# Output bias on GpSimd in phase two, other forms of routing steps on VectorE, and an earlier schedule of gathers

## The edit

In phase two GpSimd adds the output bias to `f_all` ahead of time (slot 3 of the step before), and VectorE adds the attention output in one operation. On VectorE the gap of the two best logits is no longer taken for each item but once in the tables, and ScalarE's exponential of it comes after its pads; `either` is a maximum reduction instead of a sum of two operands; `picked` is one operation instead of two. In phase three the four gathers of an item move from slots 0, 1, 2, 3 of one step to slot 3 of the step before (two), slot 0 and slot 2.

```diff
-NTOP, NPLACE = 6, 7
+NTOP, NPLACE = 5, 7
...
-        mx = sb("mx", [P, 2, 8])
+        mx_all = sb("mx_all", [P, NT, 8])
...
             dve.wait_ge(o3_ps, i.v + 1)
-            if i.phase == 2:
-                dve.wait_ge(biased, i.v - 2 * B + 1)
+            if i.phase > 0:
+                dve.wait_ge(biased, i.v - B + 1)
...
+            mx = mx_all[:, bass.ds(2 * i.b, 2)]
...
-                gap = gap_all[:, bass.ds(2 * i.b, 2)]
-                nc.vector.tensor_tensor(gap, mx[:, :, 1], mx[:, :, 0], ALU.subtract).then_inc(top, 1)
...
-                nc.vector.tensor_tensor(either[:], onehot[:, :, 0], onehot[:, :, 1], ALU.add).then_inc(placed, 1)
+                nc.vector.tensor_reduce(either[:], onehot[:].rearrange("p t r e -> p t e r"), AX.X, ALU.max)\
+                  .then_inc(placed, 1)
...
-                for t in range(2):
-                    m = nc.vector.tensor_tensor(picked[:, t], onehot[:, t],
-                                                places[:, t:t + 1].to_broadcast([P, TOP, E]), ALU.mult)
-                m.then_inc(placed, 1)
+                nc.vector.tensor_tensor(picked[:], onehot[:], places[:].unsqueeze(2).to_broadcast([P, 2, TOP, E]),
+                                        ALU.mult).then_inc(placed, 1)
...
-            if k == 3 and nxt and nxt.phase == 2:
+            if k == 3 and nxt and nxt.phase > 0:
                 pool_bias(nxt)
-            nxt3 = item(step, 3) if step_phase(step) == 2 else None
-            if nxt3:
-                pool_fetch(nxt3, k)
+            if step_phase(step) == 2:
+                d, pieces = {0: (3, (2,)), 1: (3, ()), 2: (3, (3,)), 3: (4, (0, 1))}[k]
+                if step[0] == step[3] - 3 and d == 3:
+                    pieces = range(pieces[-1] + 1) if k == 0 else pieces
+                for n in pieces:
+                    if item(step, d):
+                        pool_fetch(item(step, d), n)
...
-        NTABLE_JOBS, NTABLE = 18, 26
+        NTABLE_JOBS, NTABLE = 18, 27
...
             assert n[0] == NTABLE_JOBS
+            step(nc.vector.tensor_tensor(gap_all[:], mx_all[:, :, 1], mx_all[:, :, 0], ALU.subtract))
...
-            act.wait_ge(top, NTOP * B)
+            act.wait_ge(table, NTABLE_JOBS + 1)
             nc.scalar.activation(gap_all[:], gap_all[:], ACT.Exp).then_inc(gate_a, 1)
...
-            act_gap()
             act.wait_ge(table, NTABLE_JOBS)
             pads(act, range(E // 2, E))
+            act_gap()
             act_jobs()
```

## What the kernel has to compute

```python
# phase one
x = x + LN(attn(LN(x), w_qkv, w_out) + b_out)
# phases two and three work on f, which starts as LN(x)
for l in range(2):
    f = f + attn(ln(f, ln1[l]), wq[l], wk[l], wv[l], wo[l], ...) + bo[l]
    h = ln(f, ln2[l])
    logits = (h if l == 0 else h.mean(axis=1)) @ gate_w[l] + gate_b[l]
    vals, idx = top_k(logits, 2)
    w = softmax(vals)                      # two weights
    f = f + sum_r w[r] * ffn[l, idx[r]](h) # gelu(h @ w1 + b1) @ w2 + b2
x = x + LN(f)
```

## The kernel as it stood

| | |
|---|---|
| median of 3 runs | 1174.61 us (1172.34 to 1177.23) |
| profiled execution | 1179.62 us, span 1177.6 us |
| TensorE matmul, busy | 1025.1 us (87%) |
| VectorE, busy | 920.7 us (78%) |
| ScalarE, busy | 780.4 us (66%) |
| GpSimd, busy | 701.0 us (60%) |
| mean granted TensorE clock | 0.961 |

### One profiled run, no edit

One profiled execution on the slowest core, in us unless ns is written; L12 is line 12 of the kernel. 1 busy time (PEld: TensorE's weight loads), 2 busy tenths in 40 slices (PEclk: granted clock), 3 DMA queues, 4 the chain that ended last, 5 costly groups with the idle time before them and its releaser, 6 DMA issues. The chain is left out here.

```text
span 1177.6 us, 34922 instructions
## 1 busy us (share of the span) xinstructions
PE 1025.1 (87%) x10453; PEld 796.5 (68%) x10453; DVE 920.7 (78%) x2712; ACT 780.4 (66%) x1908; POOL 701.0 (60%) x1034
## 2 busy tenths in 40 slices
PE   1799999999999999998199998288898998989996
PEld 0567676676676766665199998166666665768986
DVE  4679999999989999997647665378898888856675
ACT  1577777777787777775078886167677776755564
POOL 3356666666667888886623332677787786533332
PEclk9999999999999999999589999699999999989999
DMA  5343122221212222221122222244222222100000
GB/s 147 101 113 83 51 56 54 53 56 52 54 51 61 65 66 65 64 68 34 54 62 69 66 70 74 65 126 124 70 63 65 59 65 53 48 2 15 19 19 22
DMA packets 120406, 73.71 MB, mean 63 GB/s; under 512 B 10688, under 2 KB 115264, under 8 KB 120256
## 3 DMA queue, kind: packets, MB, share of 16 engines
q1 hardware_dynamic: 101600, 53.12, 16.5%
q10 hardware_dynamic: 14560, 10.35, 3.2%
q0 software_dynamic: 4096, 8.40, 2.5%
HBM read 21.68 MB, written 11.60 MB: 28 GB/s over the span
## 5 line engine op out<-in xcount | busy, mean ns | idle before, releaser
L616 DVE TENSOR_REDUCE wide<-bank 128x2 f32<-128x512 f32 (+1 forms) x576 | 388.7, 678 | 55.4 <-PE bank L307 40.4
L503 ACT ACTIVATE prob<-bank 128x512 f32<-128x512 f32 x576 | 337.4, 592 | 89.2 <-PE bank L329 58.9
L902 POOL TENSOR_SCALAR_AFFINE_SELECT prob<-prob 128x512 f32<-128x512 f32 x384 | 249.9, 657 | 105.3 <-ACT prob L503 103.4
L348 PE MATMUL bank<-prob,vaug 128*32 128x256 f32 (+1 forms) x3072 | 166.9, 335 | 5.7 <-ACT oT L509 3.2
L1237 POOL COPY w_job<-w_s 128x512 f32 x104 | 67.9, 654 | 154.6 <-PE bank L1206 153.6
L315 PE MATMUL bank<-stack 126*128 126x256 bf16 x768 | 149.8, 276 | 0.0
L334 PE MATMUL bank<-stack 128*128 128x256 bf16 x768 | 148.4, 274 | 1.4 <-ACT prob L503 1.4
L1228 ACT ACTIVATE prob<-bank,b_job 128x128 f32<-128x128 f32 (+1 forms) x416 | 132.5, 400 | 23.7 <-PE bank L1206 12.3
L1217 PE MATMUL bank<-w_job,prob 128*128 128x128 f32 x1088 | 139.7, 276 | 1.9 <-issue 1.8
L348 PEld LDWEIGHTS bank<-prob,vaug 128*32 128x32 f32 x3072 | 81.7, 110 | 80.3 <-issue 48.4
L1217 PEld LDWEIGHTS bank<-w_job,prob 128*128 128x128 f32 x1088 | 132.1, 192 | 4.9 <-issue 3.6
(11 more groups left out here) (183 smaller groups left out, 2073.1 us busy)
## 6 DMA issues: line engine op xcount, KB each, us to landing
stack<-parts SPq DMA_DIRECT2D x576, 64.0 KB
w_s<-e_w ACTq DMA_DIRECT2D x32, 256.0 KB, 3.0
oT<-x_routed SPq DMA_DIRECT2D x72, 64.0 KB, 1.8
y_routed<-oT SPq DMA_DIRECT2D x36, 128.0 KB, 1.9
stack<-mT SPq DMA_DIRECT2D x192, 4.0 KB
out<-x_all SPq DMA_DIRECT2D x16, 128.0 KB, 1.8
b_all<-e_b ACTq DMA_DIRECT2D x2, 512.0 KB, 8.3
x_routed<-hk,x_at POOLq DMA_INDIRECT x64
```

The lines of the kernel that those rows point to most:

```text
L348: m = nc.tensor.matmul(o, w, (prob0, prob1)[kb][:, g % 2, h], start=kb == 0, stop=kb == 1, skip_group_check=True)
L503: nc.scalar.activation(o, s, ACT.Exp, scale=SCALE).then_inc(exp_done, 1)
L616: nc.vector.tensor_reduce(o, s, AX.X, ALU.max, negate=True).then_inc(max_done, 1)
L902: nc.gpsimd.affine_select(out=t, in_=t, compare_op=ALU.is_ge, fill=0.0, base=0, pattern=[[0, HG], [1, P]], channel_multiplier=-1).then_inc ...
```

## On the chip

New time over old: 0.9843, so faster.

The kernel takes 1155.42 us (median of 4 runs, 1154.73 to 1157.93) in place of 1173.79 us (4 runs of before): ratio 0.9843, 95% interval 0.9816 to 0.9870. That is 18.4 us less; 26 had been forecast, and the range of 1134 to 1164 us holds the time. The profiled execution has a span of 1153.4 us.

The account below looks back on a forecast made before the run. The prediction took TensorE at phase one's 97.6% busy as the pipeline's floor. From 1174.6 us it took 9 us for phase two and 17 us for phase three, giving about 1148 us, with a range of 1134 to 1164 us.

Parts of the forecast that it names:

- 17 us: Phase three: the moved gathers save 13 us in a 220 us stretch, which is 17 us over the phase's 280 us.
- three quarters of TensorE's room up to 97.6% busy: Phase three: TensorE's floor of 202.6 us allows 17.4 of 220 us; three quarters, 13 us, was counted on.
- two waits that end: Phase three, VectorE: nearly all of 13.3 us for gathered rows and part of 6.5 us for the reciprocal deviation should go.
- the term for phase two: Phase two: VectorE no longer limits, TensorE soon does; 173.9 us in place of 180, 9 us over some 265 us.
- the 97.6% of phase one: TensorE's busy share in phase one, 195.27 of 200 us, taken as the pipeline's floor for phases two and three.
- the floor: Phase two: TensorE's 169.69 us of work at 97.6% busy needs 173.9 us in place of 180, 3.4% less.
- The bias found room on GpSimd: Phase two: the bias costs GpSimd time, but it has 36 us of slack in 180 and a scatter waits anyway.
- The later exponential is hidden: Ahead of phase three's jobs: ScalarE's later exponential is hidden, since the jobs wait for their rows.
- The feared delay of the masks: Phase three, GpSimd's slot 3: delayed masks make values' matmuls wait about 1 us more per item than gathers return; kernel 1185 us.

## Looking back

### Why the prediction was right in direction and range, and too low

**The main cause.** The faster time comes mainly from the gathers of phase three. With the new schedule of gathers alone the kernel took 1160.9 us beside 1177.6 us before (ratio 0.985), and with the old schedule put back into the changed kernel 1171.7 us beside the 1155.4 us of the full change, 16.3 us more. The prediction gave them 17 us, from VectorE's waits for rows (13.3 us in 220) and for the reciprocal deviation (6.5 us in 220), bounded by what TensorE could take up. The first wait is gone and the second fell to 1.3 us. Phase three became 17.8 us shorter in the traces: from the eighth item on, the fourth gathers of successive items start 17.1 to 19.7 us apart before and 16.2 to 16.7 us after. The mechanism was right. The size is partly luck: it rests on three quarters of TensorE's room up to 97.6% busy, a share that no row gave, and TensorE, at 90% before (126.02 us in 140), came to 94% (131.26 us in 140, some records missing).

**Why the place of a gather weighs so much.** The prediction told it as two waits that end. The runs show how they reach the other engines. When VectorE waits for rows, its split of the maxima is late, and TensorE, which transposes them, stands idle: 7.2 us in 160 before, 0.6 us after. With no gather in the second of a step's four slots, but two in the third and the fourth gather still in the last, the kernel took 1184.7 us, slower than before: VectorE waited 19.1 us for rows, GpSimd 11.8 us for VectorE's moments (mean and variance) and TensorE 16.7 us in 160 us. There the waits form a ring through VectorE and GpSimd, once round in 18.4 us. This ring is not what holds the kernel before, in which GpSimd waits 0.5 us for moments in the same 160 us. It waits there for ScalarE's exponentials, 12.3 us before and 2.9 us after (first line before, second after):

```profile
POOL prob L902 <- ACT prob L503: 12.3, 9, 1.6
...
POOL prob L900 <- ACT prob L503: 2.9, 10, 0.8
```

A wider ring, from VectorE over TensorE and ScalarE to GpSimd's masks and gathers, fits these waits, but no run tests it. With the fourth gather in the second slot, early enough, but ahead of the reciprocal deviation, the kernel took 1160.0 us, and phase three 249.8 us in place of 245.2. Asking for the rows early is the larger share (1171.7 to 1160.0 us); keeping the gather out from ahead of the deviation gives some 4.6 us on top.

**The step that failed** is the term for phase two. The prediction said that VectorE would no longer limit and that TensorE, busy 94.3%, would then come to the 97.6% of phase one, 9 us in all. VectorE was relieved as forecast: 171.75 us of work in 180 became 157.39, and the second addition, the gap and most of `either` (0.470 to 0.187 us) are gone. But TensorE stayed at 94% (169.07 us in 180, some records missing), a step went from 16.94 to 16.65 us, 1.7% in place of 3.4%, and the bias and the routing forms alone gave 5.8 us (ratio 0.9951, 0.9923 to 0.9980). What the runs show in place of the floor is that the yield of a relief depends on where in the step it lies. With the second addition back on VectorE (and the bias off GpSimd), 1.36 us long in a slot where VectorE otherwise waits for TensorE, a step took only 0.08 us longer; the routing forms, whose operations lie in the last and the first slot, had given 0.21 us. That a relief pays wherever VectorE runs without a wait is not shown: with 0.7 us of its work moved out of that stretch, TensorE's wait in the first slot went (4.5 to 0.6 us in 165), but another came in the second (5.3 us), behind a split of the maxima that had grown by as much as was moved, and the step stayed at 16.67 us. What the least step of phase two is stays open; the 97.6% of phase one was no measure for it.

**What else was right.** The bias found room on GpSimd: in phase two its wait for the scatter's addresses fell from 18.7 to 11.1 us in 180. The later exponential is hidden: from phase two's last scatter addresses to phase three's first gather it is 161.4 us after and 161.9 us before. The feared delay of the masks stayed small: bias, copy and two gathers fill GpSimd from 882.86 to 886.76 us in one step, and TensorE stood idle ahead of its matmuls with the values for 3.1 us in 160 (1.3 us before), some 0.2 us more in a step and not 1 us; the profile names no releaser for these waits.

**The sum.** 9 + 17 was 26 us; the parts gave 5.4 us (1160.9 to 1155.4 us) and 16.3 us, and the whole 18.4 us against its own runs of before, which lay between 1172.3 and 1177.2 us. The range was right, its middle 7 us too low. Phase two gave 3.6 us less than its term and the gathers 0.7 us less; the other 3 us lie within the scatter of the kernel before, whose median was 1173.8 us beside the full change and 1177.6 us beside the parts.

### What to carry to other kernels

A piece that lands late is felt beyond the engine that waits for it: look at what that engine does next and who waits for that, and for two engines that wait for each other within a step; then ask for the late piece a step earlier. Here work taken from the busiest engine gave little where that engine otherwise waited for another; before forecasting from a busy share, find the slot in which the next engine waits for it. A share that another stage reaches is no floor for this one.

### What the runs showed of the hardware

A small operation of VectorE can take seven times as long when GpSimd is at work. VectorE's split of the maxima (128x8, two operands in SBUF) takes 0.17 us at its shortest; in the kernel after, in phase three, all engines in order of time:

```profile
886.78 1.23 POOL L900 TENSOR_SCALAR_AFFINE_SELECT prob<-prob 128x512 f32<-128x512 f32 x2
886.79 1.25 DVE L625 TENSOR_TENSOR wide<-wide 128x8 bf16<-128x8 f32 x1
```

It ends when the two masks end, 1.25 us later. In the same way the second addition of phase two, 0.424 us at its shortest in the kernel before, took 1.36 us in the mean from 375 to 540 us when, put back on VectorE, it fell beside GpSimd's subtractions. The reduction that replaced the sum in `either` takes 0.175 to 0.189 us in all 16 items, eleven of them beside GpSimd's masks; the sum took 0.160 to 0.614 us. The Trainium skill, "SBUF — State Buffer", section "Who interferes with whom", says that a VectorE instruction with two inputs in SBUF contends with a GpSimd instruction that reads SBUF, that the loser blocks until the other is through, and that a reduction doesn't contend on this chip; the traces agree, with 1.25 us against 0.17 for the first and the steady 0.175 to 0.189 us for the last, and here the split was held through two masks in a row. A second surprise is that this length depends on where an operation falls: with two pieces of VectorE's routing, 0.7 us each, moved one slot earlier, the mean of the split, an untouched line, rose from 260 to 443 ns in phase two.
